# Four engine orders, a combined embedding table, means and gates on GpSimd, and products of zeros in a two-layer model tower

## The chip, the core and the metric

One core of a Trainium2 chip runs the whole kernel. Its engines are TensorE (matrix products), VectorE, ScalarE, GpSimd and SyncE, each with its own instruction queue that it works through in order; 16 DMA engines move data. The metric is the device time of one execution in microseconds, as the median of several runs. In the profile the engines are PE (with PEld for its weight loads), DVE, ACT, POOL and SP; SPq and POOLq are the queues in which SP and POOL issue DMAs.

## The reference

The input is 16 sequences of 128 tokens, and the width is 256. Cut to what matters:

```python
h = LN(word_emb[x] + pos_emb[itok] + type_emb[mask]) * gamma + beta       # "E"
# layer 0, attention with random features, 16 heads, 44 features            "P"
xn = layernorm(h); q, k, v = heads(xn @ Wq.T + bq), ...
qp = exp(q.proj - |q|^2/2 - max_row) + eps; kp = exp(k.proj - |k|^2/2 - max_all) + eps
o = (qp @ (kp^T v)) / (qp . sum kp); h = h + relu((o @ Wo.T + bo) @ Wfc.T + bfc)
# layer 0, prototypes: the two nearest of 32, each a product of rank 16     "F"
xn = layernorm(h); dist = |xn - prototypes|; two nearest, softmax of -dist/temp as weights
h = h + sum_of_two(w_e * (A[e] @ (B[e] @ xn) + bias[e]))
# layer 1, causal attention with rotary positions, 16 heads                 "R"
xn = layernorm(h); q, k = rope(xn @ Wq), rope(xn @ Wk); h = h + softmax(qk/4, causal) v @ Wo
# layer 1, feed-forward with weights quantised to -1, 0, 1                   "M"
xn = layernorm(h); h = h + relu(xn @ W1q.T + b1) @ W2q.T + b2
```

## The kernel before

A tile is one sequence: 128 tokens on the partitions. There are 16 tiles, and each goes through about 140 operations with short names, which are also those of the diff. In the order of the data:

- **E**: `g` gathers three rows a token (word, position, type) on GpSimd with three indirect DMAs, `e1` and `e2` add them, then `Est`, `Eag` (mean and variance, VectorE), `Ers` (power -1/2, GpSimd), `Enm` (negated mean times it, VectorE), `Exn` (ScalarE), `esc`, `eh` (gamma, beta, GpSimd). The norms of P, F, R and M have the same five operations `?st ?ag ?rs ?nm ?xn`.
- **P**: `Phi`, `Plo` split the normalised tile into two half-precision parts, `PT` transposes both by DMA, `qk` and `v` are products; `qhi`, `qlo`, `qT`, `fQ`, `fK`, `kmx` to `kp`, `ctx`, `qmx` to `qp`, `o`, `on`, `onT`, `of`, `hP` follow.
- **F**: `Ftr`, `prt`, `nd2`, `top`, `tix`, then `near`, `dist` (GpSimd), `gap` (VectorE), `sec` (ScalarE), `gt` (four VectorE instructions: denominator, first gate, its reciprocal, both gates), `fh`, `hg`, `hgh`, `hgl`, `gsp` (gates in halves), the transpose `hgT`, the product `y`, and `hF`.
- **R**: `Rtr`, `rqk`, `rv`, the rotary products `rc`, `rs1`, `rs2` (VectorE) and their sum `rot` (GpSimd, line 500), `rh1` to `rl`, `rT1`, `rT2`, masks `mk1`, scores `s1`, maxima `ngm`, `rT3`, `mk2`, `s2`, `ex1`, `ex2`, `pvx`, `pvT`, `ro`, `roT`, `wo`, `hR`.
- **M**: `MT`, `m1`, `mh1`, `mh2`, `ml1`, `ml2`, `mT`, `m2`, `ob`, and `st`, the store.

Nearly every buffer exists once, so each operation waits on semaphores for its inputs and for the last readers of its output. The order on each engine is written by hand: the program runs 25 steps, and in step i an engine goes through its own fixed list of operations and does each for tile i - `LAG[op]`. So tile t's `qk` and tile t - 7's `m2` stand in one step on TensorE. All transposes are DMAs of SyncE's queue (lines 351 to 420), twelve DMAs a tile with the store. `BANK` says in which of PSUM's eight banks a product lies. TensorE's waits for banks are conservative ones in the middle and full ones at the edges (`s.edge`).

Setup is mixed in: weights are loaded by SyncE ahead of the steps and in `load_b`, `load_f`, `load_r`, `load_m`; ScalarE and VectorE split them into halves (`setup_*`), VectorE quantises W1 and W2 after `kd` and `on` of tiles 1 and 2, and TensorE runs 24 products of zeros (`warm_up`) before its first step. `gather(0)` is issued before GpSimd's constants are built.

Of the kernel before, what the change touches and what calls it, by code (L numbers as in the profile page):

```python
# [44 lines left out]
CS = 4.0  # L45
BR = 64
# [3 lines left out]
LAG = {  # L50
    "g": 0, "e1": 0, "e2": 0, "Est": 0, "Eag": 0, "Ers": 0, "Enm": 0, "Exn": 0,
    "esc": 0, "eh": 0, "Pst": 0, "Pag": 0, "Prs": 0, "Pnm": 0, "Pxn": 0, "Phi": 0,
    "Plo": 0, "PT": 1, "qk": 1, "v": 1, "qhi": 1, "qlo": 0, "sq": 1, "qT": 2,
    "diag": 0, "fK": 1, "kmx": 1, "kmxT": 1, "kmr": 1, "kbc": 1, "kb": 1, "kd": 1,
# [3 lines left out]
    "Fag": 1, "Frs": 2, "Fnm": 2, "Fxn": 2, "Ftr": 2, "Fhi": 2, "FT": 2, "xsq": 2,  # L58
    "prt": 2, "fh": 2, "nd2": 2, "top": 2, "near": 2, "dist": 2, "tix": 2, "tpf": 2,
    "gap": 2, "sec": 2, "gt": 2, "hg": 2, "hgh": 2, "hgl": 2, "gsp": 2, "hgT": 4,  # L60
    "y": 3, "hF": 2, "Rst": 2, "Rag": 2, "Rrs": 3, "Rnm": 2, "Rxn": 3, "Rtr": 3,
# [4 lines left out]
    "hR": 4, "Mst": 4, "Mag": 4, "Mrs": 5, "Mnm": 4, "Mxn": 5, "Mhi": 5, "Mlo": 6,  # L66
    "MT": 7, "m1": 6, "mh1": 6, "mh2": 6, "ml1": 6, "ml2": 6, "mT": 8, "m2": 8,
    "ob": 7, "st": 9,
# [28 lines left out]


def upto(t):

    return min(max(t + 1, 0), TILES)


def program(nc, A, out):
    with ExitStack() as ctx:
# [45 lines left out]
        iota = sb("iota", [P, PROTO], F16)  # L151
        consts = sb("consts", [P, 1])
# [13 lines left out]
        w2q = sb("w2q", [P, FC, D], F16)  # L166
        absum = sb("absum", [P, 2])
# [22 lines left out]
        emb = sb("emb", [P, 3, D])  # L190
        esum1 = sb("esum1", [P, D])
# [47 lines left out]
        gate1 = sb("gate1", [P, PROTO])  # L239
        gates = sb("gates", [P, PROTO])  # L240
# [31 lines left out]
        load = {x: sem(f"load_{x}") for x in "EPBFRM"}  # L272
# [8 lines left out]
        nm_ok = {x: sem(f"nm_ok_{x}") for x in "EPFRM"}  # L281
# [5 lines left out]
        diag_ok = sem("diag_ok"); dist_ok = sem("dist_ok"); e1_ok = sem("e1_ok"); e2_ok = sem("e2_ok")  # L287
        eh_ok = sem("eh_ok"); esc_ok = sem("esc_ok"); ex1_ok = sem("ex1_ok"); ex2_ok = sem("ex2_ok")
        fK_ok = sem("fK_ok"); fQ_ok = sem("fQ_ok"); fh_ok = sem("fh_ok"); g_ok = sem("g_ok")
        gap_ok = sem("gap_ok"); gsp_ok = sem("gsp_ok"); gt_ok = sem("gt_ok"); hF_ok = sem("hF_ok")  # L290
        hP_ok = sem("hP_ok"); hR_ok = sem("hR_ok"); hgT_ok = sem("hgT_ok"); hg_ok = sem("hg_ok")
        hgh_ok = sem("hgh_ok"); hgl_ok = sem("hgl_ok"); kb_ok = sem("kb_ok"); kbc_ok = sem("kbc_ok")
        kd_ok = sem("kd_ok"); ke_ok = sem("ke_ok"); kmr_ok = sem("kmr_ok"); kmxT_ok = sem("kmxT_ok")
        kmx_ok = sem("kmx_ok"); kp_ok = sem("kp_ok"); m1_ok = sem("m1_ok"); m2_ok = sem("m2_ok")
        mT_ok = sem("mT_ok"); mh1_ok = sem("mh1_ok"); mh2_ok = sem("mh2_ok"); ml1_ok = sem("ml1_ok")
# [12 lines left out]
        warm_ok = sem("warm_ok"); wo_ok = sem("wo_ok"); xsq_ok = sem("xsq_ok"); y_ok = sem("y_ok")
# [5 lines left out]
        def _(sp):  # L314
# [6 lines left out]
            def load_b():  # L321
                sp.wait_ge(g_ok, 48)
# [28 lines left out]
            def step(s):  # L351
                t = s.tile("hgT")
                if t is not None:
                    wait(sp, hgl_ok, t + 1)
                    wait(sp, gsp_ok, 3 * t + 3)
                    wait(sp, y_ok, t)
                    sp.dma_start_transpose(hgT[:, :, :], hgs[:, :]).then_inc(hgT_ok, 16)
                t = s.tile("roT")
                if t is not None:
                    wait(sp, lo_ok["r"], t + 1)  # L360
                    wait(sp, wo_ok, t)
# [52 lines left out]
                if t is not None:  # L414
# [4 lines left out]
                    if t == 0:  # L419
                        load_r()  # L420
# [1225 lines left out]
```

## Time and profile before

| | us |
|---|---|
| median of 3 runs | 524.26 |
| lowest, highest | 518.88, 526.65 |
| the profiled execution, its own time | 523.21 |
| its span, first to last instruction | 521.4 |

Over the span TensorE is busy for 76%, VectorE 72%, GpSimd 54%, ScalarE 51%. A busy time is the sum of the times in which an instruction runs; that of TensorE counts the ends of its pipelined products. What limits the kernel is read from the chain of waits, which follows the work that ended last back to what released it at each step, and from the busy time by stretch. The median lies 1.0 us above the profiled execution.

### The profile page before, as it was taken

The page shows a single profiled execution, that of the slowest core. Times are in us where ns is not written, and L with a number is a line of the kernel's source. Part 1 is how long each engine was busy: PE and PEld are TensorE (multiplying, and loading weights), DVE is VectorE, ACT ScalarE, POOL GpSimd, SP SyncE. Part 2 cuts the span into 40 slices and gives each one's busy share as a digit, 9 for nine tenths or more (in the row PEclk, how much of TensorE's full clock was granted, in tenths as well). Part 3 has the DMA queues.
Part 4 walks back from the last instruction along what each step waited for, and adds up shares of the span by engine and source line. Part 5 has one row for each costly group of instructions (what it writes and reads, how often), then busy time and mean ns, then how long its engine had stood idle before and what let it go on. Part 6 is the DMA issues. An engine that isn't in the chain of part 4 may idle for free.

```text
span 521.4 us, 11583 instructions
## 1 busy us (share of the span) xinstructions
PE 395.1 (76%) x3722; PEld 262.4 (50%) x3754; DVE 377.8 (72%) x1026; ACT 265.5 (51%) x547; POOL 283.1 (54%) x380
## 2 busy tenths in 40 slices
PE   4163726597877898888978889889888898875774
PEld 1043424364545565665655656566655665542543
DVE  5354797899596979796969696979897977573331
ACT  2146532546383838474747382938575664525320
POOL 7516364658384758584758475758585534323010
PEclk9775767889698989999999998999999999999897
DMA  5587223464648595959595859695867758263462
GB/s 156 146 221 189 38 61 75 81 114 94 113 90 127 65 186 99 166 100 167 103 165 93 156 98 170 81 205 99 170 116 152 116 121 147 62 130 82 85 115 77
DMA packets 198650, 62.94 MB, mean 121 GB/s; under 512 B 190240, under 2 KB 195648, under 8 KB 198592
## 3 DMA queue, kind: packets, MB, share of 16 engines
q1 hardware_dynamic: 196288, 55.91, 58.2%
q0 software_dynamic: 2304, 6.29, 5.3%
q8 instruction: 32, 0.52, 0.4%
q14 instruction: 26, 0.21, 0.1%
HBM read 13.42 MB, written 2.10 MB: 30 GB/s over the span
## 4 chain that ended last, share of the span: by engine, by line
DVE 19%; POOL 18%; DMA 18%; issue 15%; PE 14%; SPq 12%; ACT 3%; POOLq 0%; DVEq 0%; ACTq 0%
DMA hgT<-hgs 7%; SPq L408 5%; PE PS L1241 5%; DMA rTm<-split 4%; POOL stage_f L500 3%; PE PS L1399 3%; SPq L418 2%; POOL qe L528 2%; POOL split L508 2%; POOL emb L445 2%; POOL hres L504 2%; DMA mT<-stage_r 2%; PE PS L1341 2%; DMA xTP<-xsP 2%; POOL dist L522 1%
## 5 line engine op out<-in xcount | busy, mean ns | idle before, releaser
L1341 PE MATMUL PS<-w2q,mT 128*128 128x256 f16 x256 | 36.1, 302 | 5.5 <-DMA mT<-stage_r 5.5
L880 DVE TENSOR_REDUCE split<-PS 128x16 f16<-128x2048 f32 x16 | 36.6, 2286 | 3.7 <-PE PS L1327 3.6
L465 POOL TENSOR_TENSOR rstdR<-rstdR,consts 128x1 f32<-128x1 f32 x16 | 9.0, 559 | 54.0 <-DVE rstdR L926 54.0
L1241 PE MATMUL PS<-wqkT_hi,xTP 128*128 128x512 f16 x64 | 25.6, 444 | 16.6 <-DMA xTP<-xsP 16.6
L1318 PE MATMUL PS<-va,kp 128*88 128x34 f32 x256 | 25.6, 260 | 13.4 <-ACT kp L1192 13.4
L1592 PE MATMUL PS<-w1q,xTM 128*128 128x512 f16 x128 | 32.9, 379 | 2.3 <-DMA xTM<-xsM 1.5
L1318 PEld LDWEIGHTS PS<-va,kp 128*88 128x88 f32 x256 | 25.4, 178 | 17.5 <-ACT kp L1192 15.5
L1399 PE MATMUL PS<-faT_hi,hgT 128*128 128x256 f16 x128 | 26.2, 291 | 10.5 <-DMA hgT<-hgs 10.4
L1012 ACT ACTIVATE xnR<-hres,nmeanR,rstdR 128x256 f32<-128x256 f32 x16 | 9.6, 600 | 46.6 <-DVE nmeanR L938 46.6
L1341 PEld LDWEIGHTS PS<-w2q,mT 128*128 128x128 f16 x256 | 26.3, 108 | 13.2 <-DMA mT<-stage_r 6.6
L909 DVE SCALAR_TENSOR_TENSOR qs<-PS,qs 128x512 f16<-128x512 f32 x16 | 11.1, 691 | 29.0 <-ACT qs L1069 29.0
L1057 ACT ACTIVATE vr<-PS 128x256 f32<-128x256 f32 x16 | 6.1, 384 | 49.4 <-PE PS L1241 49.4
L1251 PE MATMUL PS<-proj_hi,qkT 128*128 128x176 f16 x128 | 23.8, 250 | 5.6 <-DMA qkT<-qs 5.6
L500 POOL TENSOR_TENSOR stage_f<-stage_f 128x512 f32<-128x512 f32 x16 | 20.3, 1266 | 9.9 <-DVE stage_f L734 9.9
L1241 PE MATMUL PS<-rwqk_hi,xTR 128*128 128x512 f16 x64 | 21.6, 378 | 4.9 <-DVE xTR L980 4.5
L528 POOL TENSOR_TENSOR qe<-qef,qe 128x704 f16<-128x704 f32 x16 | 24.4, 1523 | 0.2 <-ACT qe L1173 0.2
L1252 PE MATMUL PS<-proj_lo,qkT 128*128 128x176 f16 x128 | 23.8, 251 | 0.0
L1399 PEld LDWEIGHTS PS<-faT_hi,hgT 128*128 128x128 f16 x128 | 13.3, 104 | 19.6 <-DMA hgT<-hgs 16.7
L456 POOL TENSOR_TENSOR xso<-onorm,xso 128x256 f16<-128x256 f32 x16 | 10.8, 676 | 22.2 <-ACT xso L1009 22.2
L1327 PE MATMUL PS<-rT 48*128 48x128 f16 x256 | 10.9, 230 | 15.5 <-DMA rT<-split 15.4
L1241 PE MATMUL PS<-fbT_hi,xTF 128*128 128x512 f16 x64 | 21.8, 381 | 0.0
L1009 ACT ACTIVATE split<-stage_f 128x256 f16<-128x256 f32 (+1 forms) x48 | 19.9, 477 | 2.9 <-POOL stage_f L500 2.7
(282 smaller groups left out, 1419.9 us busy)
## 6 DMA issues: line engine op xcount, KB each, us to landing
out<-outb SPq DMA_DIRECT2D x16, 128.0 KB
w<-in_w1T SPq DMA_DIRECT2D x1, 1024.0 KB, 4.9
w<-in_w2T SPq DMA_DIRECT2D x1, 1024.0 KB, 7.9
stage_p<-in_wqkT SPq DMA_DIRECT2D x1, 512.0 KB, 3.7
stage_f<-in_fbT SPq DMA_DIRECT2D x1, 512.0 KB, 4.4
stage_f<-in_faT SPq DMA_DIRECT2D x1, 512.0 KB, 4.2
stage_r<-in_rwqk SPq DMA_DIRECT2D x1, 512.0 KB, 5.3
rT<-split SPq DMA_TRANSPOSE x32, 3.3
```

The costliest lines, as they stand in the source:

```text
L408: sp.dma_start_transpose(qpT[:, :, :], qe[:, :, :].rearrange("p j n -> p (j n)")).then_inc(qp_ok, 16)
L500: g.tensor_tensor(rot[:, :, :].rearrange("p h d -> p (h d)"), rc[:, :], rs[:, :], ALU.add).then_inc(rot_ok, 1)
L528: g.tensor_tensor(qel[:, :, 0:MP], pairs(qef), qeh[:, :, 0:MP], ALU.subtract).then_inc(qel_ok, 1)
L880: v.tensor_reduce(slots(48)[:, 0:H, 0].rearrange("p (c j) -> p j c", j=4), PS[:, BANK["mk1"]:BANK["mk1"] + 4, :].rearrange("p j (c k) -> p ...
L1009: return a.activation(dst, src, ACT.Copy)
L1241: last = pe.matmul(dst, xT[x][:, xp, :], wp[:, c, :], start=(n == 0), stop=(n == 3 * KC - 1 and bias is None))
L1251: pe.matmul(dst, qkT[:, c0 + c, :], proj_hi[:, :], start=True, stop=False)
L1252: last = pe.matmul(dst, qkT[:, c0 + c, :], proj_lo[:, :], start=False, stop=True)
L1318: last = pe.matmul(PS[0:MP, BANK["ctx"], 2 * VA * j:2 * VA * (j + 1)], kp[:, j * MP:(j + 1) * MP], va[:, 2 * j:2 * j + 2, :].rearrange("p ...
L1341: pe.matmul(PS[:, BANK["m2"], 0:D], mT[:, j, :], w2q[:, j % FC, :], start=(j == 0), stop=False)
L1399: pe.matmul(PS[:, BANK["y"], 0:D], hgT[:, xp, :], wp[:, c, :], start=(c == 0 and xp == 0 and wp is whi["faT"]), stop=False)
L1592: pe.matmul(dst, xT["M"][:, n, :], w1q[:, n % KC, cols], start=(n == 0), stop=False)
```

## The change

The operations and their values stay, with these exceptions.

- **Embedding.** A table `pt` of 256 rows (position + type) is made once in the device's memory: two loads, one VectorE addition, one store from SyncE. A token then needs two gathers and one addition (`e1` is gone), with the index position + 128 x type.
- **Means.** The negated mean of each norm moves from VectorE (`?nm`) to GpSimd, behind the power in `?rs`.
- **Gates.** `gap` moves to GpSimd behind `dist`. `gt` moves to GpSimd as three instructions, the denominator and its reciprocal (now a power -1) are `ws` on GpSimd, and `gsp`'s two copies are one.
- **Orders.** `LAG` and the hand-written order give way to `PLACE`, one number for each operation in tiles: `due(engine)` sorts all (operation, tile) pairs by tile + `PLACE`. All tiles have the same numbers.
- **Banks.** `BANK` is new, and TensorE's bank waits are made by `free`, which waits for the exact readers and only if it hasn't already.
- **Zeros.** `keep_warm` issues products of zeros into the bank that the next product overwrites, before the wait for data, in the counts of `WARM`.

```diff
-LAG = {"g": 0, "e1": 0, "e2": 0, "Est": 0, ...}
+START = (0.0, 1.0, 2.0, ...)
+STRETCH = (1.0, 1.0, 1.0, ...)
+PLACE = {
+    "g": (0.2159, 0.2159, 0.2159), "e2": (0.8327, 0.8327, 0.8327), "Est": (0.3074, 0.3074, 0.3074), "Eag": (0.3595, 0.3595, 0.3595),
...
+    "prt": (3.8542, 3.8542, 3.8542), "fh": (4.0384, 4.0384, 4.0384), "nd2": (3.0807, 3.0807, 3.0807), "top": (3.0816, 3.0816, 3.0816),
+    "near": (3.6193, 3.6193, 3.6193), "tix": (3.148, 3.148, 3.148), "tpf": (2.8317, 2.8317, 2.8317), "dist": (3.6302, 3.6302, 3.6302),
+    "sec": (2.8463, 2.8463, 2.8463), "gt": (3.8239, 3.8239, 3.8239), "ws": (4.1138, 4.1138, 4.1138), "hg": (3.1995, 3.1995, 3.1995),
...
+WARM = {
+    "fQ": {0: 9, 1: 14},
+    "kmxT": {0: 10, 1: 3},
+    "ctx": {0: 8, 1: 4, 2: 4, 3: 4, 4: 4},
+    "o": {0: 4, 1: 19, 5: 3},
+    "of": {0: 7, 1: 8},
+    "Ftr": {0: 2},
+    "fh": {0: 2},
+    "Rtr": {2: 4, 3: 4, 15: 3},
+    "y": {15: 5},
+    "s1": {15: 2},
+    "mk2": {15: 3},
+    "s2": {15: 4},
+    "pvx": {15: 6},
+    "m1": {15: 5},
+    "m2": {15: 11},
+}
...
+def due(engine):
+    def place(op, t):
+        return START[t] + STRETCH[t] * PLACE[op][0 if t < FIRST else 2 if t >= LAST else 1]
+    return sorted(((op, t) for op in ENGINE[engine] for t in range(TILES)), key=lambda x: (place(*x), x[1]))
...
 @block.sync
             sp.dma_start(ids[:, :, :], A["ids"]).then_inc(ids_in, 16)
+            get("T", pos_rows, A["pos"])
+            get("T", pt_rows.rearrange("p r n -> p (r n)"), A["type"].partition_broadcast(P))
...
+            sp.wait_ge(pt_ok, 1)
+            sp.dma_start(A["pt"].rearrange("(r p) n -> p r n", p=P), pt_rows).then_inc(pt_out, 16)
             get("E", gamma[:, :], A["gamma"].partition_broadcast(P))
...
 @block.gpsimd
+                elif op == "e2":
+                    wait(g, g_ok, 32 * (t + 1))
+                    wait(g, xn_ok["E"], t)
+                    g.tensor_tensor(esum[:, :], emb[:, 0, :], emb[:, 1, :], ALU.add).then_inc(e2_ok, 1)
...
+                    g.tensor_tensor(rstd["E"][:, 1:2], rstd["E"][:, 0:1], consts[:, 0:1], ALU.pow).then_inc(rs_ok["E"], 1)
+                    wait(g, rs_ok["E"], 2 * t + 1)
+                    g.tensor_scalar(nmean["E"][:, :], mv["E"][:, 0:1], rstd["E"][:, 1:2], -1.0, ALU.mult, ALU.mult).then_inc(rs_ok["E"], 1)
...
+                    g.tensor_tensor(dist[:, :], near[:, :], halves[:, :], ALU.pow).then_inc(dist_ok, 1)
+                    wait(g, dist_ok, 2 * t + 1)
+                    g.tensor_scalar(gap[:, :], dist[:, 1:2], dist[:, 0:1], temp[:, 2:3], ALU.subtract, ALU.mult).then_inc(dist_ok, 1)
...
+                    g.tensor_scalar(first[:, :], iota[:, :], topf[:, 0:1], None, ALU.is_equal).then_inc(gt_ok, 1)
+                    wait(g, sec_ok, t + 1)
+                    g.tensor_scalar(gate1[:, :], iota[:, :], topf[:, 1:2], second[:, 0:1], ALU.is_equal, ALU.mult).then_inc(gt_ok, 1)
+                    wait(g, gt_ok, GT * t + 2)
+                    g.tensor_tensor(gates[:, :], first[:, :], gate1[:, :], ALU.add).then_inc(gt_ok, 1)
...
+                    g.tensor_scalar(wsum[:, 0:1], second[:, :], 1.0, None, ALU.add).then_inc(ws_ok, 1)
+                    wait(g, ws_ok, 2 * t + 1)
+                    g.tensor_tensor(wsum[:, 1:2], wsum[:, 0:1], consts[:, 1:2], ALU.pow).then_inc(ws_ok, 1)
...
+            g.wait_ge(ids_ok, 1)
+            rows_of(0, 0)
...
+            g.wait_ge(ids_ok, 4)
+            g.wait_ge(pt_out, 16)
+            rows_of(1, 0)
...
 @block.vector
+            v.wait_ge(ids_ok, 3)
+            v.scalar_tensor_tensor(out=ids[:, 1, :], in0=ids[:, 2, :], scalar=float(POS), in1=ids[:, 1, :], op0=ALU.mult,
+                                   op1=ALU.add).then_inc(ids_ok, 1)
+            v.wait_ge(load["T"], 16 * 2)
+            v.tensor_tensor(pt_rows, pt_rows, bc(pos_rows.unsqueeze(1), [P, TYPES, D]), ALU.add).then_inc(pt_ok, 1)
             v.memset(rows_all[BR:, :], 0.0).then_inc(rows_zero, 1)
...
 @block.tensor
+            def free(name, sem_, readers):
+                if readers > waited.get(name, 0):
+                    pe.wait_ge(sem_, readers)
+                    waited[name] = readers
+
+            def keep_warm(name, t):
+                for _ in range(WARM[name].get(t, 0)):
+                    pe.matmul(PS[:, BANK[name], :], warm[:, 0:P], warm[:, :], start=True, stop=True)
...
+                elif op == "m2":
...
+                    free("ob_ok", ob_ok, t)
+                    free("ro_ok", ro_ok, issued["pvT"])
...
+                    keep_warm("m2", t)
+                    wait(pe, mT_ok, 16 * (t + 1))
```

In the new orders a period of each engine's queue, where it bears on the prediction, reads: VectorE `top kb tix kd ro hg`; GpSimd `near dist rl gt e2 hgl rol`, then `Ers Mlo onl ws esc eh Rrs g Frs Prs Mrs Plo rot qel`; SyncE `hgT roT onT rT3 qT MT mT PT st qp rT2 rT1`. Before, SyncE's was `hgT roT rT3 onT qT MT mT rT2 rT1 qp st PT`.

## Rows read from the trace of the kernel before

**Rows 1.** Busy time by stretch: start:end, length, engines, clock, DMA share, GB/s.

```profile
0.00:93.40 93.40, 45.46 (x271) 27.87 (x271) 58.47 (x153) 35.44 (x63) 46.56 (x76) 0.74 0.51 124
93.40:474.20 380.80, 320.00 (x3230) 216.14 (x3260) 305.70 (x846) 218.82 (x465) 229.84 (x297) 0.96 0.70 124
474.20:521.40 47.20, 29.60 (x221) 18.38 (x223) 13.66 (x28) 11.24 (x22) 6.73 (x9) 0.88 0.47 92
329.15:354.25 25.10, 22.28 (x239) 15.07 (x234) 21.30 (x61) 15.54 (x34) 17.02 (x23) 1.00 0.78 139
```

**Rows 2.** Instructions of line 500: min/median/max ns, first and last start.

```profile
L500 POOL TENSOR_TENSOR stage_f<-stage_f x16: 1259/1266/1270, 93.4 to 474.2; 128x512 f32<-128x512 f32 x16
```

**Rows 3.** Chain of waits through one period: start, us, what.

```profile
329.15 1.27 POOL stage_f L500
...
335.23 2.79 SPq L408
...
340.20 4.55 DMA hgT<-hgs
...
344.80 1.48 PE PS L1399 x12
...
346.43 0.49 DVE hres L914
```

**Rows 4.** Timeline of TensorE, four products of 512 columns.

```profile
332.64 1.03 PE L1592 MATMUL PS<-w1q,xTM 128*128 128x512 f16 x4
```

**Rows 5.** Groups of VectorE instructions, 197 to 403 us: busy us, mean ns, idle.

```profile
L830 DVE TENSOR_SCALAR gate<-iota,topf,second 128x32 f32<-128x32 f16 x8 | 6.3, 787 | 0.0
...
L811 DVE TENSOR_SCALAR gap<-dist,temp 128x1 f32<-128x1 f32 x8 | 2.2, 273 | 3.4 <-POOL dist L522 3.4
...
L833 DVE SCALAR_TENSOR_TENSOR gates<-iota,topf,gate 128x32 f32<-128x32 f16 x8 | 1.9, 232 | 0.0
...
L717 DVE TENSOR_SCALAR nmeanE<-mvE,rstdE 128x1 f32<-128x1 f32 x8 | 1.6, 204 | 0.0
```

**Rows 6.** Instructions of line 868: min/median/max ns.

```profile
L868 DVE CAST hgs<-gates x16: 168/1119/1133, 78.9 to 460.4; 128x32 f16<-128x32 f32 x16
```

**Rows 7.** Timeline of all engines around one such copy.

```profile
337.71 1.18 POOL L540 TENSOR_TENSOR hgs<-hg,hgs 128x512 f16<-128x512 f32 x1
337.80 1.12 DVE L868 CAST hgs<-gates 128x32 f16<-128x32 f32 x1
```

**Rows 8.** Groups of GpSimd instructions, 197 to 403 us.

```profile
L445 POOL DMA_INDIRECT emb<-in_type,ids x8 | 7.6, 946 | 2.4 <-issue 2.4
...
L469 POOL TENSOR_TENSOR esum<-emb 128x256 f32<-128x256 f32 x8 | 5.7, 716 | 1.6 <-DMA emb<-in_type,ids 1.6
...
L489 POOL TENSOR_TENSOR rstdE<-rstdE,consts 128x1 f32<-128x1 f32 x8 | 4.4, 549 | 4.8 <-DVE rstdE L709 4.8
...
L512 POOL TENSOR_SCALAR near<-top 128x2 f32<-128x2 f32 x8 | 1.8, 227 | 0.0
```

**Rows 9.** Timelines of SyncE and VectorE in the start.

```profile
3.94 3.67 SPq L430 DMA_DIRECT2D proj<-in_projT  x8
...
8.62 0.38 DVE L608 TENSOR_SCALAR gamma<-gamma 128x256 f32<-128x256 f32 x1 [2.12 <-DMA beta<-in_beta]
...
13.94 0.43 DVE L697 BATCH_NORM_STATS2 statsE<-esum 128x6 f32<-128x256 f32 x1 [0.64 <-POOL esum L479]
```

**Rows 10.** Chain of waits, fill: first and last of 28 TensorE pieces.

```profile
25.52 2.72 PE PS L1241 x6
...
80.62 0.69 PE PS L1369 x24
```

**Rows 11.** Chain of waits in the drain.

```profile
489.34 5.38 issue
...
509.28 1.92 PE PS L1341 x16
...
515.08 3.60 PE PS L1341 x16
```

More of the change, by code:

```diff
@@ L45 @@
 CS = 4.0
+GT = 3
 BR = 64
 LOW = BR // 2
[L50 to L54, printed above, removed]
[3 rows of a table removed]
[L58 to L61, printed above, removed]
[4 rows of a table removed]
-    "hR": 4, "Mst": 4, "Mag": 4, "Mrs": 5, "Mnm": 4, "Mxn": 5, "Mhi": 5, "Mlo": 6,
-    "MT": 7, "m1": 6, "mh1": 6, "mh2": 6, "ml1": 6, "ml2": 6, "mT": 8, "m2": 8,
-    "ob": 7, "st": 9,
+FIRST, LAST = 3, 13
@@ new lines @@
+ENGINE = {
+    "SP": "PT qT qp onT hgT rT1 rT2 rT3 roT MT mT st".split(),
+    "POOL": "g e2 Ers esc eh Prs Plo qel onl Frs near dist gt ws hgl Rrs rot rl rol Mrs Mlo".split(),
+    "DVE": "Est Eag Pst Pag qlo diag kmx kmr kb kd ctxt qmx qb qd ctl od on hP Fst Fag FT nd2 top tix hg gsp hF Rst Rag RT rc rs1 rs2 ngm rd ro hR Mst Mag ml1 ml2 ob".split(),
+    "ACT": "Exn Pxn Phi qhi sq ke kp va qe1 qe2 cth onh Fxn Fhi xsq tpf sec hgh Rxn Rhi rh1 rh2 rh3 vr ex1 ex2 oh roh Mxn Mhi mh1 mh2".split(),
+    "PE": "qk v fK kmxT kbc ctx fQ o of Ftr prt fh y Rtr rqk rv mk1 s1 mk2 s2 pvx pvT wo m1 m2".split(),
@@ L291, in program @@
[L291 to L295, printed above, removed]
@@ L510, in step @@
-                if t is not None:
-                    wait(g, top_ok, t + 1)
-                    g.tensor_scalar(near[:, :], top[:, 0:2], -1.0, None, ALU.mult).then_inc(near_ok, 1)
-                t = s.tile("Prs")
-                if t is not None:
-                    wait(g, ag_ok["P"], 2 * t + 2)
-                    wait(g, xn_ok["P"], t)
-                    g.tensor_tensor(rstd["P"][:, 1:2], rstd["P"][:, 0:1], consts[:, :], ALU.pow).then_inc(rs_ok["P"], 1)
-                t = s.tile("dist")
@@ L519, in step @@
-                if t is not None:
-                    wait(g, near_ok, t + 1)
-                    wait(g, gap_ok, t)
-                    g.tensor_tensor(dist[:, :], near[:, :], halves[:, :], ALU.pow).then_inc(dist_ok, 1)
-                t = s.tile("qel")
-                if t is not None:
-                    wait(g, qe1_ok, t + 1)
-                    wait(g, qe2_ok, t + 1)
-                    wait(g, qp_ok, 16 * t)
-                    g.tensor_tensor(qel[:, :, 0:MP], pairs(qef), qeh[:, :, 0:MP], ALU.subtract).then_inc(qel_ok, 1)
@@ L1320, in step @@
                     last.then_inc(ctx_ok, 1)
-                t = s.tile("s1")
-                if t is not None:
-                    wait(pe, rT1_ok, 16 * (t + 1))
-                    wait(pe, rT2_ok, 16 * (t + 1))
-                    for h in range(H):
-                        o = SLOT * (h % 2)
-                        last = pe.matmul(scores(h), rT[o:o + PARTS, h // 2, :], rT[o:o + PARTS, HP + h // 2, :],
-                                         start=False, stop=True, skip_group_check=True)
-                    last.then_inc(s1_ok, 1)
@@ L1384, in step @@
-                t = s.tile("y")
-                if t is not None:
+                        pe.wait_ge(v_set, 14)
+                    free("hP_ok", hP_ok, t)
+                    free("hF_ok", hF_ok, issued["y"])
+                    free("ob_ok", ob_ok, issued["m2"])
+                    free("ro_ok", ro_ok, issued["pvT"])
+                    free("qd_ok", qd_ok, issued["fQ"])
+                    keep_warm("of", t)
+                    wait(pe, T_ok["o"], 16 * (t + 1))
+                    split_product(PS[:, BANK["of"], 0:D], "o", "wof", rows["of"][:, :]).then_inc(of_ok, 1)
@@ L1507, in step @@
-                t = s.tile("pvx")
-                if t is not None:
+                elif op == "pvx":
+                    free("oh_ok", oh_ok, t)
+                    free("sq_ok", sq_ok, issued["qk"])
+                    free("ml2_ok", ml2_ok, issued["m1"])
+                    keep_warm("pvx", t)
                     wait(pe, vr_ok, t + 1)
```

1448 lines of the change are left out of this document (667 added, 781 removed), and 27 rows, old and new, of tables (BANK, LAG, PLACE).

## The prediction

> **What bounds the kernel now.** I read four views, in this order. First the busy time by stretch. GpSimd's rotary add of line 500 runs once a tile, so its first and last start cut the span: 93.4 us of fill, 380.8 us of middle and 47.2 us of drain [rows 1, 2]. Between sixteen starts lie fifteen periods, so one period is 380.8 / 15 = 25.39 us. In one of them, 25.10 us long, TensorE is busy 22.28 us at the full 2.4 GHz, VectorE 21.30, GpSimd 17.02 and ScalarE 15.54, while the DMA engines are busy for 0.78 of it [rows 1]. TensorE is the longest and still idles 2.8 us; no engine alone sets 25.4.
>
> What does is in the chain of waits through that same period [rows 3]. It goes from the rotary add through GpSimd's queue to SyncE's transpose of line 408 at 335.23 (6.1 us), through SyncE's queue to the transpose of `hgs` at 340.20 (5.0), over that transfer (4.6), TensorE's product `y` (1.6), and VectorE's queue from 346.43 on, and ends at the next add (7.8 us, its last part on GpSimd and ScalarE). Most neighbours in it have no data in common: the chain moves from one tile's work to another's because each queue is issued in a fixed order. The reader is to see a limit made of four orders, not of arithmetic. In the fill the same holds with the setup among it, and TensorE is at a mean clock of 0.74 [rows 1].
>
> **The orders and the bank map.** These are the largest term. The old order interleaves steps by an integer lag; the new one sorts every (operation, tile) by `PLACE`. The matrix work of a tile is the same and `free` waits only for the readers of banks really shared, so the floor is TensorE's busy time, 22.3 us; that would give 25.4 - 22.3 = 3.1 us a period. The other bound is nothing, if new couplings replace the old. I can find one coupling of the new order: VectorE issues `hg` with four operations between it and `top`, while `hg` now needs `near`, `dist`, `gap` and the three gate instructions from GpSimd, with `rl` queued among them. By the nearest rows this is 0.2 + 0.6 + 0.25 + 1.2 + 0.75 = 3.0 us [rows 7, 8], perhaps half of it a stall, and VectorE, with 4 us idle a period, can bear that. The depth is not changed: `qk` of tile 0 stands at 2.19 and `m2` of tile 15 at 15 + 9.09, 21.9 periods later; before they were 22 steps less three places of 25 apart, the same. I take a little over half of the 3.1, **1.7 us a period, 15 x 1.7 = 25.5 us**. That is a choice between bounds, not a measured number.
>
> **Means and gates off VectorE.** Each tile loses five negated means of 204 ns, `gap` (273), the gate of line 830 (787), `gates` (232), and three as short or shorter, a second copy, the denominator and its reciprocal, for which I take 0.16 each: 5 x 0.204 + 0.273 + 0.787 + 0.232 + 0.48 = 2.8 us [rows 5]. VectorE falls from 21.3 to 18.5 us a period. No such microsecond is a microsecond of the span: VectorE has 4 us idle in a period, and of the five means no more than half can lie in the chain's stretch on VectorE, 0.5 us. They are the slack that lets a new order work, so they are inside the 1.7 us and not added to it.
>
> GpSimd pays. No row has its small operation with a per-row scalar. The nearest below is its two-column `near`, 227 ns; the nearest above is the one-column power, 549 ns [rows 8]. The ten new small ones are arithmetic like `near`, not powers, so I take 0.25 us each, plus one power for the reciprocal: 3.0 us. It gives back one addition (0.72) and one gather (0.95, with 0.3 of issue) [rows 8]: net +1.1 us, so 18.1 us, still the third. At 549 ns each it would be 17.0 + 6.0 - 2.0 = 21.0 us, level with TensorE; that is the upper bound and feeds the slower rival.
>
> On a side effect, the trace first: VectorE's copy of 32 columns at line 868 took 168 ns at best but 1,119 ns in the median [rows 6], and its end at 338.92 falls on the end of GpSimd's 1.18 us subtraction at 338.89 [rows 7]. So short VectorE copies wait for a GpSimd instruction. The Trainium skill (SBUF — State Buffer, section "SBUF: two separate sides") states this as an exclusive lock of a shared port pair, held for the whole instruction; the trace agrees. The rule speaks both ways here: line 830's exposed instruction (787 ns) leaves VectorE, but GpSimd holds the pair more often, at worst for another 1 us on the one copy that stays (up to 1.1 us a period). The sum is made without it, since that copy is held in most periods already.
>
> **The combined embedding table.** In the middle it is the gather and the addition counted above. In the start it adds a chain: two loads, a VectorE addition of 512 columns, a store to memory, then the second gather. Now gamma and beta are issued before 3.9 us and VectorE rescales them at 8.62; eight `proj` loads follow from 3.94 to 7.61, and the first statistics start at 13.94, 0.6 us after setup ends [rows 9]. In the new order VectorE stands before its memsets until both tables have landed. By 5 us from issue to use (gamma and beta, about 3.5 to 8.6) that is at about 6; its addition ends by 6.8, and only then SyncE issues the store, gamma, beta and `proj`. All of SyncE's later loads move by some 3 us, and with them VectorE's setup, which waits for gamma and for `proj`. GpSimd's `gather(0)` of the table waits for the store, near 10, but its four selects cover the gather. **Cost +3 us** (0.5 to 6), on the path, because tile 0's first statistics are.
>
> **Products of zeros.** There are 113 in the fill (tiles 0 to 5) and 39 in the drain (tile 15). Warm, a 512-column product takes (1.03 - 0.38) / 3 = 0.22 us of queue [rows 4], cold twice that: 25 us warm in the fill, where TensorE idles 93.4 - 45.5 = 47.9 us, and 8.5 in the drain, where it idles 17.6. They fit, if put where the gap is. In the fill the chain crosses TensorE in 28 pieces of 15.3 us together, the first and last of them in [rows 10]. With a mean clock of 0.74, half the time is at 1.2 GHz; full clock would save about 15.3 x 0.5 / 2 = 4 us. Only the groups behind zeros profit: **-3**. In the drain the last `m2` takes 3.60 us against 1.92 for the one before it [rows 11]: **-2**.
>
> **Rest of fill and drain.** VectorE's 2.8 us a tile and the new order also act on three to four tiles of the fill, up to 2.8 x 3.5 = 10 us: I take half, **-5**. In the drain 5.38 us are an order's wait, before `xsr` [rows 11]; half of it, **-2.5**.
>
> **Sum.** -25.5 + 3 - 3 - 2 - 5 - 2.5 = -35 us on the profiled span of 521.4, so 486.4; with 1.8 us outside the span (523.2 for that execution) 488. The median shown is 524.3, 1.1 above the profiled one, so I say **489 us**.
>
> **Rivals.**
> 1. *TensorE becomes the bound* (0.14). All idle time in the middle goes: 15 x 3.1 = 46.5 instead of 25.5, so 468. For it: TensorE's busy time even counts overlaps at the ends of groups. Against: transposes take 0.78 of the DMA engines and rise with the rate.
> 2. *The orders bring nothing* (0.17): the chain closes over other queues and only the parts act. 0.3 us a period for the means is 4.5; with +3, -3 and -2 for start and zeros that is 518. For it: one order's coupling is replaced by another's, as the `hg` stall above.
> 3. *Zeros in the way* (0.07): a product of zeros is issued before the wait, so it delays ready data. If half of the 33 us falls after the data is there, +16: 505.
> 4. *GpSimd becomes the queue that all wait on* (0.12). It now has 17.0 us of work and 8 us of waits in a period. Place: the pow-and-mean pairs and `gt`, which stand before `rol`, `e2` and `hgl`. If its waits stay and its work grows by 1.1 to 4 us, the period is 26.5 to 29.4; at 26.4 it is 15 us more, with the start +3, against -5 from the zeros: 536. It decides against the change from 0.7 us more a period. The wait that [rows 6, 7] show would do the same from VectorE's side: eleven more GpSimd instructions, 3.0 us in all, could hold a VectorE one each, 3 us a period at most. The skill's page named above has it as its rule.
>
> **How the numbers follow.** My forecast has 0.50. Its own range, from 1.0 to 2.4 us a period and the bounds of the start, is 475 to 503. With rivals 1 and 3 whole, and the near part of rival 2, 468 to 514 leaves out less than 2 in 10. A change of about 2%, 10.5 us, is what a measurement of this kernel can tell from none: faster than 513.8 are the forecast and rivals 1 and 3, with a little of rival 2, 0.73; within 2% 0.16; slower 0.11.
>
> **What would show it.** Right: line 500's starts 23.7 us apart; TensorE busy about 22 of them; the chain of a period no longer crossing from line 408's transpose to `hgT`; VectorE near 18.5 and GpSimd near 18 us a period; first statistics near 17 us; a fill clock above 0.85; the last `m2` near 2 us. Wrong: a period above 25 with GpSimd or `hg` on the chain (rivals 2, 4); real products that start right behind a zero product with their data long there (rival 3); GpSimd's small operations at 0.5 us or more. The weakest term is the 1.7 us a period, for which no row stands.

## The result: a hundredth slower, and the profile after

| | before | after |
|---|---|---|
| median, us | 525.08 (26 runs) | 529.56 (26 runs) |
| lowest, highest | 518.60, 530.15 | 524.05, 536.46 |
| ratio after / before | | 1.010, 95% interval 1.007 to 1.013 |
| profiled execution, its span | 523.21, 521.4 | 527.83, 526.1 |

489 us was forecast, with a range of 468 to 514; the change costs about 5 us. Stage by stage (busy time by stretch of the changed kernel; start:end, length, engines, clock, DMA share, GB/s; the cuts are the first and last rotary add, now line 570):

```profile
0.00:108.70 108.70, 66.36 (x367) 34.70 (x367) 58.13 (x144) 36.50 (x64) 47.45 (x91) 0.83 0.43 110
108.70:479.90 371.20, 321.14 (x3259) 214.46 (x3289) 281.01 (x683) 217.94 (x461) 260.47 (x426) 0.97 0.67 122
479.90:526.10 46.20, 34.56 (x243) 19.16 (x242) 13.06 (x26) 12.07 (x24) 7.28 (x11) 0.89 0.43 92
```

Against [rows 1]: the fill went from 93.4 to 108.7 us (+15.3), the middle from 380.8 to 371.2 (-9.6; a period from 25.39 to 24.75), the drain from 47.2 to 46.2 (-1.0). The sum, +4.7 us, is the difference of the spans. Neither half was forecast: the middle gained 0.64 us a period instead of 1.7, and the fill lost where it should have gained.

Of three kernels below (no zeros, zeros in the drain only, all edits together) the profiled execution was 4.4 to 5.4 us above the median, so of their profiles the fill, single periods and single waits are read, and the length of the middle only where this is said.

Why only 0.64 stands in the waits of the changed kernel (engine and line waited for: us, times, longest) and in GpSimd's timeline of one period:

```profile
ACT xso L982 <- DVE onorm L821: 60.8, 16, 7.1
DVE hg L865 <- POOL gates L547: 48.1, 16, 3.3
```

```profile
314.00 0.24 POOL L528 TENSOR_SCALAR near<-top 128x2 f32<-128x2 f32 x1
314.32 0.73 POOL L534 TENSOR_TENSOR dist<-near,halves 128x2 f32<-128x2 f32 x1
315.16 0.38 POOL L536 TENSOR_SCALAR gap<-dist,temp 128x1 f32<-128x1 f32 x1
315.52 1.15 POOL L573 TENSOR_TENSOR split<-stage_f,split 128x512 f16<-128x512 f32 x1
316.65 0.39 POOL L543 TENSOR_SCALAR first<-iota,topf 128x32 f32<-128x32 f32 x1
317.04 0.47 POOL L545 TENSOR_SCALAR gate<-iota,topf,second 128x32 f32<-128x32 f32 x1
317.59 0.25 POOL L547 TENSOR_TENSOR gates<-first,gate 128x32 f32<-128x32 f32 x1
```

`hg` waits 48.1 / 16 = 3.0 us on average (1.5 in tile 0, 2.6 to 3.3 in the others), until GpSimd has gone through `near` to `gates`, with `rl` (line 573) in between. This is the stall of 3.0 us that the prediction found and let pass. It is on the chain of the period (changed kernel; start, us, what):

```profile
312.50 0.91 POOL qe L516
...
317.59 0.26 POOL gates L547
...
321.49 0.34 DVE statsE L746
...
322.77 0.58 POOL rstdE L494
...
324.29 0.68 POOL xso L519
324.99 1.19 SPq L413
326.27 1.26 SPq L432
327.63 3.36 DMA qkT<-qs
```

The reader is to see that GpSimd stands in this chain twice: what is late before `gates` is late for VectorE's next operations, for GpSimd's next power, for SyncE's queue and for the transpose behind it. Before, the chain crossed from line 408's transpose to `hgT` [rows 3]; that crossing is gone, and this one is in its place. In other periods the chain leaves GpSimd at `gates` too, but goes through the copies of `hgs` and the transpose `hgT` (296.44, 4.25 us), so a late `gates` is paid there as well.

The fill is in the chain of its first 75 us (changed kernel):

```profile
7.77 5.32 DMA beta<-in_beta
...
17.13 0.35 DVE statsE L746
...
41.20 0.28 ACT va L1052
41.53 3.80 PE PS L1240 x9
...
54.70 1.38 PE PS L1240 x4
...
67.45 5.59 PE PS L1240 x14
```

Line 1240 is the product of zeros. Three groups, 10.8 us together, lie on the chain; each starts when the last reader of its bank is done. A fourth, 19 zeros before `o(1)`, the chain shows only as 5.3 us in which GpSimd waits for `xso`:

```profile
89.59 5.85 PE L1240 MATMUL PS<-warm 128*128 128x512 f16 x19 [5.52 <-DVE ctxt L810]
```

```profile
90.03 0.44 DVE L814 TENSOR_TENSOR ctl<-ctxt,cth 88x272 f16<-88x272 f32 x1 [0.17 <-ACT cth L982]
```

`ctl`, the last input of `o(1)`, is there at 90.5, and `o(1)` starts at 95.3. By how soon the same products start in the kernel with zeros in the drain only (below), an estimate is that the four groups hold ready data back for 3.6, 0.2, 4.5 and 4.7 us, 13 us together. The group of 1.38 us costs almost nothing, since `ctl(0)` is ready only at 55.6. `va(0)` ends at 41.5 because it stands on ScalarE behind setup copies, and `fQ(0)` waits for it, since the new map puts `v` into a bank of `fQ`.

### The profile page after: what moved, and what is told of

It is laid out like the page before. It is cut to its first block, busy times and chain, and to the rows that moved or that the text cites. A ratio compares the mean times of both kernels' runs of the same rounds, so it can differ in the third digit from the quotient of the medians.

```text
span 526.1 us, 11515 instructions
## 1 busy us (share of the span) xinstructions
PE 422.1 (80%) x3867; PEld 268.3 (51%) x3897; DVE 352.2 (67%) x852; ACT 266.5 (51%) x547; POOL 315.2 (60%) x525
## 4 chain that ended last, share of the span: by engine, by line
POOL 25%; PE 18%; issue 16%; DVE 15%; DMA 13%; ACT 8%; SPq 4%; POOLq 0%; ACTq 0%; DVEq 0%
PE PS L1183 5%; DMA hgT<-hgs 5%; DMA qkT<-qs 4%; POOL split L573 3%; PE PS L1403 3%; POOL qe L516 2%; PE PS L1240 2%; POOL dist L534 2%; DVE hgs L876 2%; ACT qef L1060 2%; SPq L413 2%; POOL emb L480 2%; SPq L432 2%; POOL gap L536 1%; POOL gate L545 1%
## 5 line engine op out<-in xcount | busy, mean ns | idle before, releaser
L1240 PE MATMUL PS<-warm 128*128 128x512 f16 x143 | 42.7, 447 | 17.1 <-DVE ctxt L810 6.1
L865 DVE SCALAR_TENSOR_TENSOR hg<-PS,gates 128x512 f32<-128x512 f32 x16 | 11.1, 691 | 48.1 <-POOL gates L547 48.1
L982 ACT ACTIVATE xso<-onorm 128x256 f16<-128x256 f32 x16 | 6.7, 416 | 60.8 <-DVE onorm L821 60.8
L1240 PEld LDWEIGHTS PS<-warm 128*128 128x128 f16 x143 | 14.7, 110 | 37.4 <-issue 10.5
L1535 PE MATMUL PS<-w2q,mT 128*128 128x256 f16 x256 | 30.6, 273 | 1.3 <-DMA mT<-stage_r 1.3
L550 POOL TENSOR_TENSOR hgs<-hg,hgs 128x512 f16<-128x512 f32 x16 | 18.8, 1172 | 14.5 <-ACT hgs L982 14.5
L494 POOL TENSOR_TENSOR rstdE<-rstdE,consts 128x1 f32<-128x1 f32 x16 | 9.1, 566 | 30.0 <-DVE rstdE L752 30.0
L1321 PEld LDWEIGHTS PS<-va,kp 128*88 128x88 f32 x256 | 21.3, 158 | 10.2 <-ACT kp L1067 6.6
L776 DVE TENSOR_REDUCE PS<-PS 128x16 f32<-128x704 f32 x16 | 14.4, 899 | 16.8 <-PE PS L1194 16.2
L570 POOL TENSOR_TENSOR stage_f<-stage_f 128x512 f32<-128x512 f32 x16 | 20.4, 1273 | 7.7 <-DVE stage_f L910 7.5
L562 POOL TENSOR_TENSOR rstdR<-rstdR,consts 128x1 f32<-128x1 f32 x16 | 8.8, 549 | 26.6 <-DVE rstdR L893 26.5
L1139 ACT ACTIVATE stage_p<-PS 128x1024 f32<-128x1024 f32 x16 | 16.4, 1023 | 15.5 <-PE PS L1465 15.5
```

What stands on the lines that cost most here:

```text
L550: g.tensor_tensor(hgs[:, R2:2 * R2], hg[:, :], hgs[:, 0:R2], ALU.subtract).then_inc(hgl_ok, 1)
L570: g.tensor_tensor(rot[:, :, :].rearrange("p h d -> p (h d)"), rc[:, :], rs[:, :], ALU.add).then_inc(rot_ok, 1)
L1139: a.activation(pfull[:, 0:2, :, :], PS[:, BANK["mk1"] + 0:BANK["mk1"] + 2, :].rearrange("p j (c q) -> p j c q", c=4), ACT.Exp)\
L1240: pe.matmul(PS[:, BANK[name], :], warm[:, 0:P], warm[:, :], start=True, stop=True)
L1321: last = pe.matmul(PS[0:MP, BANK["ctx"], 2 * VA * j:2 * VA * (j + 1)], kp[:, j * MP:(j + 1) * MP], va[:, 2 * j:2 * j + 2, :].rearrange("p ...
L1535: pe.matmul(PS[:, BANK["m2"], 0:D], mT[:, j, :], w2q[:, j % FC, :], start=(j == 0), stop=False)
```

## The experiments

Each kernel ran beside the kernel before on the same chip; ratios are to that. The middle is read from the first and last rotary add, in fifteenths.

**Without zeros.** `WARM = {name: {} ...}`.

> All 152 products of zeros in front of data are left out; nothing else changes (they never reach the output). Theory A (zeros in the way): in the changed kernel's fill, three groups of zeros lie on the chain, 3.80 us before fQ(0), 1.38 us and 5.59 us before fQ(1). They start when TensorE is released for the group, so the data would have been used at once. Without them the fill (start to the first rotary add at 108.7 us) gets 5 to 9 us shorter, the granted clock of the fill falls below 0.83, the middle stays, the drain loses what the zeros gave it, 1.7 us at the last m2. Whole: 3 to 7 us less than the changed kernel, 521 to 525 beside its 528. Theory B (zeros pay): the lower clock makes the fill's products dearer by more than the zeros cost, the time rises by 3 us or more.

Measured: 529.2 us, ratio 1.009 (1.004 to 1.013).

**Zeros in the drain only.**

```diff
-for _ in range(WARM[name].get(t, 0)):
+for _ in range(WARM[name].get(t, 0) if t == TILES - 1 else 0):
```

> The 113 products of zeros of tiles 0 to 5 are left out, the 39 of tile 15 stay. Theory A: the fill as in the run without any, the drain as in the changed kernel (46.2 us, last m2 near 1.9 us), so 1 to 2 us less than the run without any zeros and 5 to 9 less than the changed kernel: 519 to 523. Theory B: 1 to 2 us less than the run without any, but above the changed kernel.

Measured: 524.0 us, ratio 1.001 (0.996 to 1.006). The fill of the two, and the rotary adds of the second (min/median/max ns, first and last start):

```profile
0.00:100.70 100.70, 48.85 (x277) 29.99 (x277) 58.24 (x144) 36.45 (x64) 47.55 (x90) 0.71 0.47 119
0.00:101.20 101.20, 49.33 (x277) 30.06 (x277) 58.22 (x144) 36.45 (x64) 47.50 (x90) 0.71 0.43 118
```

```profile
L570 POOL TENSOR_TENSOR stage_f<-stage_f x16: 1268/1274/1280, 101.2 to 481.2; 128x512 f32<-128x512 f32 x16
```

The fill gets 8.0 and 7.5 us shorter at a mean clock of 0.71 instead of 0.83. In these two executions the first loads landed later; counted from the first transpose (28.0 and 28.3 us, 26.6 in the changed kernel) to the first rotary add, it is 72.7 and 72.9 us instead of 82.1, so the zeros cost the fill about 9.3 us: they bought the clock and paid more for it than it gave. By the ratios, leaving out the fill's zeros saves 0.9%, 5 us, as theory A had it; leaving out those of the drain as well gives that back, 0.8% (4 us, on intervals that just overlap). The drain's last `m2` took 2.67 us without zeros and 1.92 with, and the drain 48.5 and 46.4, in two executions about equally far above their medians. Theory A was wrong in one size: without any zeros it had 3 to 7 us less than the changed kernel, and there was no difference, since the drain's zeros are worth 2.1 us by the drain's length and about 4 by the ratios, more than the 1.7 us it took for them.

**rl behind the gates.** `"rl": 4.6378` becomes `4.83`.

> One number of the order: GpSimd does rl (the subtraction of 1.13 us) after the gates of the tile that is in the F stage instead of between gap and the gates. Theory A (the stall of hg bounds the period): the gates come 1.1 us earlier in every period, the 3.0 us stall of hg falls to about 1.9, and the period of 24.75 us falls by 0.5 to 1.1, so 8 to 16 us less in the middle, 512 to 520 beside 528. Theory B (another queue closes the chain at the same length, or rl is now late for rT1 and rT2): the stall shrinks, but the period stays within 0.2 us of 24.75, the time within 3 us.

Measured: 532.6 us, ratio 1.016 (1.007 to 1.024); 16 waits of `hg` take 31.8 us instead of 48.1. The chain of a period:

```profile
320.77 1.13 POOL split L573
321.91 1.84 SPq L423
...
323.86 3.22 DMA rT<-split
...
327.12 0.62 PE PS L1455 x16
```

The stall shrank by 1.0 us, as expected, and the time did not fall: `rl` itself feeds the transpose before the scores, which is now on the chain. The middle is 377.6 us, 6.4 longer than in the changed kernel, of which the first three periods have 5.4 (82.9 after 77.5) and the other twelve 1.0 (294.7 after 293.7); so neither theory held to its size. In the two orders tried, one of GpSimd's two customers, `gates` or `rl`, waits. That points to the load at this place rather than its order, and the next run takes it away.

**Gap and gates on VectorE**, in the new orders; the denominator and its reciprocal (`ws`) stay on GpSimd:

```diff
-    "POOL": "... near dist gt ws hgl ..."        # gap is inside dist
+    "POOL": "... near dist ws hgl ..."
-    "DVE": "... top tix hg gsp ..."
+    "DVE": "... top tix gap gt hg gsp ..."       # gt: gate1, gates
```

> The changed kernel with gap and the gates back on VectorE (two gate instructions right ahead of hg; sum and reciprocal stay on GpSimd; no order changed otherwise). rl then follows dist directly, and hg waits for dist, gap, the exponential and two gate instructions instead of gap, rl and three gate instructions on GpSimd. Theory A (the chain through GpSimd's gates closes the period): VectorE's stall before hg falls from 3.0 to about 1.5 us, all that GpSimd does later comes 1.1 to 1.5 us earlier, the period falls by 0.7 to 1.3 us, 510 to 518 beside 528. Theory B (ScalarE's and TensorE's queues close it at nearly the same length, since rl placed later did not shorten the period either): stall shorter, period within 0.3 us of the changed kernel's, 524 to 530.

Measured: 511.1 us, ratio 0.979 (0.969 to 0.990). The rotary adds, and what VectorE does ahead of `hg`:

```profile
L557 POOL TENSOR_TENSOR stage_f<-stage_f x16: 1267/1272/1279, 107.9 to 461.9; 128x512 f32<-128x512 f32 x16
```

```profile
305.94 0.27 DVE L851 TENSOR_SCALAR gap<-dist,temp 128x1 f32<-128x1 f32 x1 [0.29 <-POOL dist L534]
306.49 0.58 DVE L855 TENSOR_SCALAR gate<-iota,topf,second 128x32 f32<-128x32 f32 x1 [0.27 <-ACT second L1100]
307.11 0.66 DVE L857 SCALAR_TENSOR_TENSOR gates<-iota,topf,gate 128x32 f32<-128x32 f32 x1
307.80 0.69 DVE L863 SCALAR_TENSOR_TENSOR hg<-PS,gates 128x512 f32<-128x512 f32 x1
```

354.0 us of middle, 23.60 a period, 1.15 less than the changed kernel: theory A. From the end of `dist` to the end of `gates` it is now 1.9 us instead of 2.8, and `rl` and everything behind it on GpSimd come earlier too. This one part of the change cost 17 us, with VectorE then busier (301.7 us of the middle instead of 281.0).

**The same load elsewhere.** The last kernel, with four more GpSimd instructions a tile, behind `ws`:

```diff
+for n in range(4):
+    g.tensor_scalar(pad[n][:, :], iota[:, :], temp[:, 2:3], None, ALU.is_equal).then_inc(padded, 1)
```

> The kernel with gap and gates on VectorE (511 us, 23.6 us a period), and four more GpSimd instructions of 32 columns a tile (about 0.38 us each, 1.5 us together, results unused) behind the power of the sum of gates, where GpSimd later idles. So GpSimd works about as long as in the changed kernel, but not ahead of hg. Theory A (what counted was the place, ahead of hg): period stays within 0.3 us of 23.6, time 509 to 516. Theory B (what counted was GpSimd's load, or VectorE's copies held by it): the period goes back to 24.5 or more, 523 to 530.

Measured: 515.3 us, ratio 0.985 (0.981 to 0.990).

```profile
L549 POOL TENSOR_SCALAR pad<-iota,temp 128x32 f32<-128x32 f32 x64 | 22.4, 373 | 0.0
```

```profile
L561 POOL TENSOR_TENSOR stage_f<-stage_f x16: 1269/1272/1282, 110.4 to 468.4; 128x512 f32<-128x512 f32 x16
```

1.5 us of GpSimd work a tile at this place cost 358.0 / 15 - 23.60 = 0.27 us a period (GpSimd is busy for 262.3 us of the middle, as in the changed kernel's 260.5); `gap` and the gates, 0.38 + 0.39 + 0.47 + 0.25 = 1.5 us too, had cost 1.15 ahead of `hg`. The place counts, far more than GpSimd's total.

**Means and gates in the old orders.** The kernel before, with means and gates moved as in the change (`gt` behind `dist`, `ws` behind `Plo`); three gathers, and `gsp`'s two copies, as before:

> The kernel before with the means and the gates on GpSimd (mean behind the power, gap behind dist, gates and their sum behind it), in the old orders and with the old three gathers. Theory A (the moves are on the chain of gates and not free without an order made for them): GpSimd works 3.0 us a tile more, the chain near-dist-gap-gates gets longer, the period grows by 0.5 us or more, 8 to 20 us more than before, 532 to 544. Then the new orders are worth more than the 0.64 us a period that the whole change shows. Theory B (VectorE's relief counts): period shorter, time 515 to 522.

Measured: 555.4 us, ratio 1.062 (1.052 to 1.072). Chain of a period:

```profile
322.63 0.67 POOL dist L541
...
323.41 0.39 POOL gap L543
...
324.73 0.25 POOL gates L555
324.98 1.49 POOL qe L561
326.48 1.78 SPq L409
```

**Means alone in the old orders:**

```diff
+                    g.tensor_scalar(nmean["R"][:, :], mv["R"][:, 0:1], rstd["R"][:, 1:2], -1.0, ALU.mult, ALU.mult)
```

behind each of the five powers, and not on VectorE.

> The kernel before with only the five negated means on GpSimd, behind the powers; gap and gates stay on VectorE. It splits the 30 us that means and gates together cost in the old orders. Theory A (the gates' chain ahead of hg carries it): 1.3 us more GpSimd work a tile, of which at most one or two means (0.3 us each) lie on the chain, 522 to 532. Theory B (any work added to GpSimd in the old orders costs, since its queue was on the chain at each tile): half of the 30 us or more, 538 to 550.

Measured: 529.2 us, ratio 1.010 (1.006 to 1.013).

The middles of these two, 410.2 and 384.2 us, are 27.35 and 25.61 a period, beside 25.39. By the ratios the means cost 5 us, theory A, and the gates with `ws` some 27 more. With means and gates moved, the changed kernel stands at 24.75, 2.6 us a period below the old orders; with the gates on VectorE it is 23.60 against 25.61, 2.0 below (`ws` is on GpSimd in the first of these and on VectorE in the second, which no run separates). Each pair also differs by the table, 0.28 us a period by the next run, so that the new orders and banks come out at 2.3 and 1.7 us a period. This holds with the fill's zeros in; without them the middle is longer (**va first** below), and the same differences give 1.8 and, from the profile of all edits together, which is 4.4 us or 0.3 a period above its median, 1.1.

**The table in the old orders**, alone:

> The kernel before with the combined embedding table alone (two loads, one addition, one store, two gathers a token, one addition less a tile on GpSimd); orders, banks, means and gates as before. Theory A: the table costs its start chain and gives little back in the middle, where GpSimd is not the bound: first statistics near 17 us instead of 13.94, time 2 to 4 us above the kernel before, 526 to 528 beside 524. Theory B: the 2.0 us a tile that GpSimd no longer works pay for it through GpSimd's queue, 0.2 us a period or more: time equal or lower.

Measured: 525.4 us, ratio 1.002 (0.997 to 1.007).

Its rotary adds run from 96.8 to 473.4 us: the fill is 3.4 us longer, the middle 376.6 us, 0.28 a period shorter. Both theories were half right: the start costs what was said, and the middle, where GpSimd works 1.3 us less a period (210.4 us after 229.8), gives it back. The 0.28 rests on one profile of each kernel.

**gamma and beta first.**

```diff
+            get("E", gamma[:, :], A["gamma"].partition_broadcast(P))
+            get("E", beta[:, :], A["beta"].partition_broadcast(P))
             sp.wait_ge(pt_ok, 1)
             sp.dma_start(A["pt"].rearrange("(r p) n -> p r n", p=P), pt_rows).then_inc(pt_out, 16)
-            get("E", gamma[:, :], A["gamma"].partition_broadcast(P))
-            get("E", beta[:, :], A["beta"].partition_broadcast(P))
```

> SyncE issues the loads of gamma and beta before it waits for the combined table and stores it. Theory A (the table's 3.1 us at the start lie on the chain because beta is issued at 7.77 and lands at 13.09): beta lands 2 to 2.5 us earlier, the first statistics start near 15 us instead of 17.0, and the time falls by 2 to 2.5 us. Theory B (the second gather waits for the store, which now comes later): the embedding sum ends at 15.9 us or later in the changed kernel and takes over as the last input, the first statistics move by less than 1.2 us, and so does the time.

Measured: 527.7 us, ratio 1.007 (1.003 to 1.012). Chain of its start:

```profile
6.87 4.49 DMA pt<-wneg
...
14.97 0.73 POOL esum L490
15.73 0.44 DVE statsE L746
```

The first statistics come 1.3 us earlier and then wait for the store of the table and the gather behind it: between the two theories. The time's 1.5 us are within the two intervals.

**va first.** ScalarE's `setup_o` and `setup_f` called behind `va(0)` instead of `sq(0)`, zeros as in the second run.

> The changed kernel without the zeros of tiles 0 to 5 (as in the earlier run of that kind), and with ScalarE's setup copies of tile 0 done behind its va instead of ahead of it. Theory A (in the fill fQ(0) waits for a bank that v(0) now shares with it, and va(0) stands behind 4.2 us of setup copies): va(0) ends near 35 us instead of 43.3, fQ(0) starts near 39 us, right behind the setup products, the fill gets 3 to 4 us shorter, and the time falls by 3 to 4 us below the 524 of that run. Theory B: the setup copies are themselves what VectorE and TensorE wait for next (fK(0) and of(0) need them), and the fill moves by less than 1 us.

Measured: 524.0 us, ratio 1.002 (0.998 to 1.006): no gain.

```profile
40.25 1.23 DVE fbT_lo L649
41.48 0.82 DVE PS L776
...
43.42 0.81 DVE kmx L790
```

```profile
240.42 2.31 SPq L413
242.82 1.26 SPq L432
244.18 5.42 DMA qkT<-qs
```

`fQ(0)` starts at 38.5 us, as theory A had it, but `kmx(0)` comes only 3.2 us earlier than with the zeros of the drain only, 1.1 of them because this execution's loads landed earlier: now VectorE's own setup is in front of it. From the first transpose on, the fill is 1.6 us shorter, between the theories, and the time is the same. The second fence is a period of 28.4 us in its middle: an issue of 2.3 us instead of 1.2, and a transpose of 5.4 instead of 3.4. All three kernels of the new orders with gates on GpSimd and no zeros in the fill have a period of 28.2 to 28.4 at this tile, the changed kernel has none above 26.3. That is about half of what this middle loses: it is 378.4 us, 7.2 longer than the changed kernel's, though TensorE is busy for 322.0 us of it after 321.1. So most of what the fill gains without its zeros is given back in the middle, and the zeros cost less time than fill. What makes the middle longer, and the transposes late, was not settled.

**All together.** Gates on VectorE, zeros in the drain only, gamma and beta first, va first.

> The changed kernel with four edits together: gap and gates on VectorE, no zeros for tiles 0 to 5, gamma and beta loaded ahead of the table's store, ScalarE's setup copies behind va(0). If their gains add (18 + 5 + 1.5 + 0 below the changed kernel's 529): 503 to 507, with a fill near 97 us, a period near 23.7 and the drain as it was. If the fill's gain is given back in the middle, where the lower clock and a late group of transposes cost a period of 28 us in the runs without zeros: 508 to 512.

Measured: 504.5 us, ratio 0.961 (0.956 to 0.966), by the ratio 20 us less than the kernel before. The time is what the gains add up to. The fill is 97.9 us long. The middle, 363.2 us or 24.2 a period where 23.7 was expected, is 9.2 us longer than with the gates' move alone; 4.4 of these can be this execution's, and the rest is the loss seen under **va first**.

## Why the prediction was wrong, step by step

| us | forecast | measured |
|---|---|---|
| fill (table +3, zeros -3, rest -5) | -5 | +15.3 |
| middle (orders, with means and gates inside) | -25.5 | -9.6 |
| drain (zeros -2, wait -2.5) | -4.5 | -1.0 |

Of the 40 us between forecast and result, the fill has 20 and the middle 16.

**The step that failed in the middle** is this sentence: "perhaps half of it a stall, and VectorE, with 4 us idle a period, can bear that". The stall was the whole 3.0 us on average, in 15 of the 16 tiles 2.6 or more. Whether an engine has idle time says nothing of whether a wait on it is borne: the instructions queued behind `hg` are the ones GpSimd's next power and SyncE's next transposes wait for. Taken away with the gates' move, it gave 371.2 - 354.0 = 17.2 us. It should have been priced as a term of its own. It was also put under the wrong head, the orders, and taken to come with them; it comes with the gates' move. **The step that failed in the fill** is "They fit, if put where the gap is": the zeros, put at -3, cost the fill about 9.3 us (below).

**The 1.7 us a period for orders and banks** were called a choice between bounds, and no row stood for them. The runs give 1.7 with the gates on VectorE and 2.3 with the gates on GpSimd, both with zeros in the fill, and 1.1 to 1.4 and 1.8 without. The size was right, and luck has a part in it. With the gates back on VectorE the middle is 354.0, 26.8 below the kernel before, where the prediction said 25.5 below; but about 4 us of that come from the table, to which the prediction gave nothing in the middle.

**Means and gates off VectorE.** The levels were met: VectorE is busy for 281.0 / 15 = 18.7 us a period (18.5 said), GpSimd for 17.4 (18.1 said). The changes were not. The prediction started from one period (21.3 and 17.0 us), and the mean of all fifteen before was 20.4 and 15.3 [rows 1]; so VectorE lost 1.6 us instead of 2.8 and GpSimd gained 2.0 instead of 1.1. GpSimd's small instructions took 0.24 to 0.47 us, the eleven 3.6 us a tile instead of 3.0. Sizes near, their place wrong. Rival 2 had this stall as its example, and rival 4 named the place (`gt` on GpSimd) and the right kind of price, 1.15 us a period measured for the gates; its 536 was too high because it gave the new orders no gain of their own.

**The table**, +3 on the path: first statistics at 17.04 after 13.94, 3.1 us, in the way described; the first transpose is issued 5.0 us later (26.6 after 21.6), 4.0 with the table alone. That 0.28 us a period come back in the middle was left out.

**Zeros in the fill**, -3 said: they cost 9.3 us of fill (82.1 - 72.8, counted from the first transpose) and 5 us of time. The mistake was "they fit, if put where the gap is", counted against all of TensorE's idle time. They are issued in front of a wait, in the order of the queue; idle time elsewhere is no room for them. Rival 3 had this, at 16 us for the time. The fill's clock rose from 0.74 to 0.83, near the 0.85 named as a sign that the step is right, and the step was wrong: the clock was the wrong sign.

**Zeros in the drain**, -2 said: the last `m2` took 1.92 after 3.60; with them the drain is 2.1 us shorter and the median about 4, so the size was near.

**Rest of the fill**, -5 said: the measured 15.3 us are 5.0 ahead of the first transpose, 9.3 for the zeros, and 1.0 for all the rest. VectorE's relief, for which up to 10 us were counted, does not take place here: VectorE is busy for 58.1 us of the fill after 58.5. Without zeros the fill waits for setup copies and for products at the low clock.

**The order's wait in the drain**, -2.5 said: the wait before `xsr` grew from 5.38 [rows 11] to 9.48 us. The drain as a whole is 1.0 shorter. Chain, and timeline of the same instruction with what ended its wait:

```profile
492.86 9.48 issue
...
521.48 1.92 PE PS L1535 x16
```

```profile
502.38 0.67 POOL L576 TENSOR_TENSOR xsr<-rout,xsr 128x256 f16<-128x256 f32 x1 [9.52 <-ACT xsr L982]
```

So this was misread as an order's wait. `xsr` waits for its data: the last tile's scores, exponentials, product with `v`, transpose and `rout` run one after the other from 494.7 to 501.8, and ScalarE's half of `xsr` ends at 502.3. The wait before the change ended in the same way (5.41 us, for ScalarE's `xsr`). Six zeros before `pvx(15)` end at 498.3, 0.6 us after the exponentials, and are part of it; what else moved this data against the neighbouring tile's was not tried.

## What to carry to other kernels

- Price a move between engines by the chain through the instruction that consumes it: from the last input to that consumer, with everything queued between on the new engine. Idle time of the engine that waits is no cover when the instructions behind the waiting one feed the others.
- If a stall can be shortened by reordering but the time does not follow, look for a second customer of the engine at that place, and try to take work away from it there. As much work put where the engine idles cost a quarter.
- Products that only keep the clock up are paid when they stand before ready data. Compare the stage's length, not its clock, and then the whole time: what the fill gained without them was in part lost in the middle.

## What the runs showed that was not expected

- VectorE's short instructions are held by GpSimd's in the kernel before, the changed one and the one with the gates back on VectorE, only others of them: the copy of the gates took 180 ns in all tiles once the gates were on VectorE, while the subtraction behind it then took 1,080 in the median (309.70 to 310.79, where GpSimd's own subtraction runs from 309.58 to 310.74). Changed kernel:

```profile
L876 DVE CAST hgs<-gates x16: 180/1079/1083, 89.4 to 466.1; 128x64 f16<-128x64 f32 x16
```

  The Trainium skill (Perfetto Trace Analysis, section "Optimizing Scalar/DVE Operations") warns that moving work between GpSimd and VectorE may not help, because they share a port. The outcome agrees. The reason is here for the most part another: 1.5 us more of GpSimd a tile off the chain cost 0.27 us, so most of the 1.15 was the wait, not the port.
- TensorE's 16 products of `ctx(0)` took 1.45 us behind zeros and 2.54 without, and the fill without was still 7.5 us shorter.
- The transpose `qkT`, 3.1 to 3.5 us in most tiles, takes 5.3 to 5.4 in the same tile of the three kernels without zeros in the fill (4.2 to 4.3 in one more tile of two of them). Issues of 1.8 to 2.4 us instead of 1.2, for `xTo` and `rTm`, stand in four or five tiles of these kernels and in four of the changed one, mostly with no slow `qkT` behind them. Open.
